# Attention over 8192 keys: weighted sums four score tiles at a time in 32-column tiles, with projections in fours and a ring of eight

## The chip, the cores and the metric

The kernel runs on the 8 cores of one Trainium2 chip. A core has one engine for matmuls (TensorE; PE in the profile, its weight loads PEld), a vector engine (DVE), a scalar engine for activations (ACT), GpSimd (POOL) and SyncE (SP), the last two used here for issuing transfers. Each engine works through its own list in order; semaphores tie the lists together. The metric is device time in microseconds (us) of the slowest core, as the median of several executions.

## The reference

`x` is 2 x 8192 x 1024. Per row it is normalised (`xn`), goes through a latent attention of 16 heads of 64 and through a gated feed-forward, and the product of both is added to `x`:

```python
xn = _layernorm(x)
h = layernorm(xn) * ln_scale + ln_bias
c_q, c_kv = h @ w_down_q.T, h @ w_down_kv.T            # 512 wide
q, k, v = c_q @ w_up_q.T, c_kv @ w_up_k.T, c_kv @ w_up_v.T   # 16 heads of 64
q, k = rope(q), rope(k)
attn = softmax(q k^T / 8) ; s = (attn @ v) @ w_out.T + xn
g = silu(xn @ base_w.T + base_b + 2 * lora(xn, softmax(router)))
x = x + s * g
```

(The listing is shortened; `top_k` in the reference isn't part of its output.)

## The kernel before

Each core computes 2048 query rows of one batch, over all 8192 keys, for all heads. Phase 1 (until about 420 us) normalises, transposes and down-projects. It also builds keys, queries and values of head pair 0. Then comes the attention, eight head pairs `g`, four query chunks `c` of 512 rows (`QC`) each, and 64 key tiles `k` of 128 keys: 2048 steps `i`. Tile `i` holds the scores of 128 keys against 512 queries for both heads of the pair, 128 x 1024 numbers in two PSUM banks. There are two such buffers, `score(i)`, used in turn.

- `qk` (lines 613 to 632): two matmuls, `L628` and `L630`, one for each head, with 64 rows of weights each. They write the scores of tile `i`. Before tile `i` may be written the exponential of tile `i - 2` must have left its buffer (`s_empty`, line 625).
- `exp` (`L1069`, ACT): one activation over 128 x 1024 writes `probs`, a ring of `R = 6` tiles in SBUF. It waits for `qk` (`s_full`), and for the `av` that read the ring's slot.
- `av` (lines 634 to 660): for a pair of tiles, four matmuls `L650` of 64 columns (the values of one head each, accumulated in bank 4), then four matmuls `L659` of 32 columns, which add up the exponentials (bank 5).
- `evac` (DVE): at the end of a chunk both accumulators are copied out; this releases them to the next chunk (`acc_free`). `bc` (`L668`), `rcp` and `aomul` then divide by the sums.

Between these, TensorE builds the next head pair. A chunk of it is `qp` and `kp` (four matmuls of 128 x 512, `L589` and `L585`), `qrot` and `rot` (one matmul, `L601`) and `v` (four parts of four 128 x 128 matmuls, `L609`). The feed-forward (`lm`, `gmt`, `u`, nine matmuls) is spread in the same way, and the output projection (`po`, `L724`, eight matmuls a tile) over the last three chunks. All of these share two PSUM banks, `b0` and `b1`. A result has to be taken from its bank by DVE before the bank is given out again (`take` and `give` in `tensor_program`); `rot` and `qrot` also need what DVE made of `kp` and `qp`.

The order is written out in advance as one list of stages, `ORDER`, from which each engine's program takes its own. `_steps` writes the attention's part: in step `i` it emits `exp(i)`, `qk(i + 2)`, `av` when `k` is odd, then, in steps of even `k`, the next entry of `_pulls(g)`, two parts of the build. `_steps` spreads these evenly over 120 such steps of a head pair. In the last head pair three parts of `po` are emitted in each such step.

Of the kernel before, what the change touches and what calls it, by code (L numbers as in the profile page):

```python
# [17 lines left out]
NG = 8  # L18
NCH = 4
NK = 64  # L20
# [74 lines left out]
    return in_maps  # L95

NT = NG * NCH * NK
R = 6
BANK = {"t0": 0, "t1": 1, "c0": 2, "c1": 3, "c2": 4, "c3": 5, "b0": 6, "b1": 7}
WHERE = {}  # L100
SLOT = {}
# [3 lines left out]
def _use(key, slot):  # L105

    WHERE[key] = slot
# [12 lines left out]
def _parts(key, slot, n):  # L120
    _use(key, slot)
    return [[key + (p,)] for p in range(n)]


def _build_job(g, ch):


    out = []
    if ch < 4:
        out += _parts(("qp", g, ch), "b1", 4)  # L130
    out += _parts(("kp", g, ch), "b0", 4)
    if ch < 4:
        out += _parts(("qrot", g, ch), "b1", 1) + [[]]
    out += _parts(("v", g, ch), "b1", 4)
    out += _parts(("rot", g, ch), "b0", 1)
    return out
# [15 lines left out]
def _pulls(g):  # L152

    out = []
    lo, hi = 64 * g // 7, 64 * (g + 1) // 7
    done = lo
    for ch in range(16):
        job = _build_job(g + 1, ch)  # L160
        job[0] = [("kin", 16 * g + ch + 2)] + job[0]
        if ch == 0 and g < 6:
            job[0] = [("wu", g + 2)] + job[0]
        out += job
        if done < lo + (hi - lo) * (ch + 1) // 16:
            out += _ffn_job(done)
            done += 1
        if len(out) % 2:
            out.append([])
    return [out[i] + out[i + 1] for i in range(0, len(out), 2)]  # L170


def _phase1():
# [47 lines left out]
def _steps():  # L221


    later = {}
    queue = []
    last = "b0"

    def after(step, *stages):
        later.setdefault(step, []).extend(stages)

    for st in (("ffnw",), ("kin", 0), ("kin", 1), ("fxin", 0), ("qk", 0),
               ("qk", 1)):
        yield st
    for i in range(NT):
        g, idx = divmod(i, 256)
        c, k = divmod(idx, NK)
        e = i // NK
        yield ("exp", i)
        if i + 2 < NT:
            yield ("qk", i + 2)  # L240
        if k % 2 and k > 1:
            yield ("av", i // 2)
        if k == 2:
            yield ("av", i // 2 - 1)
        if k == NK - 1:
            yield ("evac", e)
        if k == 4 and e:
            _use(("bc", e - 1), "b0" if last == "b1" else "b1")
            yield ("bc", e - 1)
            for p in range(4):  # L250
                after(i + 1 + p, ("rcp", e - 1, p))
            after(i + 5, ("aomul", e - 1))
            if g == NG - 1 and c:
                after(i + 6, ("po_ready", c - 1))
        if i == 7 * 256:
            yield ("wout",)
            yield ("atin", 0)
            yield ("atin", 1)
            yield ("gein", 0)
            yield ("gein", 1)  # L260
        if idx == 0 and g < NG - 1:
            pulls, slots = _pulls(g), 0
            size = len(pulls)
        if k % 2 == 0 and k not in (2, 4):
            if g < NG - 1:
                slots += 1
                while (size - len(pulls)) * 120 < size * slots:
                    for st in pulls.pop(0):
                        yield st
                        last = WHERE.get(st[:-1], last)  # L270
                        if st[0] == "lm":
                            after(i + 3, ("gex", st[1]))
                            after(i + 5, ("gat", st[1]))
                        if st[0] == "u" and st[3] == 8:
                            for d, what in ((3, "eu"), (5, "es1"),
                                            (6, "rec0"), (7, "rec1"),
                                            (8, "rec2"), (9, "rec3"),
                                            (10, "g"), (11, "xn"),
                                            (12, "xg"), (13, "e")):
                                after(i + d, (what, st[1], st[2]))  # L280
            else:
                for part in queue[:3]:
                    last = WHERE[part[0][:-1]]
                    yield from part
                queue = queue[3:]
        for st in later.pop(i, ()):
            if st[0] == "po_ready":
                queue += _po_parts(st[1])
            else:
                yield st  # L290
    for part in queue:
        yield from part
    e = NT // NK - 1
    _use(("bc", e), "b0")
    yield ("bc", e)
    for p in range(4):
        yield ("rcp", e, p)
    yield ("aomul", e)
    for part in _po_parts(NCH - 1):
        yield from part  # L300
# [23 lines left out]
def build_nc():  # L324
# [63 lines left out]
    ffn_gm = T("ffn_gm", [128, 64], BF16)  # L388
    ffn_gt = T("ffn_gt", [64, 128], BF16)

    AR = 23552
    arena = T("arena", [128, AR], F32)
    ar = arena[:, :]
    arb = ar.bitcast(BF16)
# [59 lines left out]
    def v_res(g):  # L454
        return v1 if g % 2 else v0[:, :]
# [7 lines left out]
    def bank(b):  # L463
        return ps[:, 512 * b:512 * (b + 1)]
# [47 lines left out]
    def prob(i, h):  # L512
        o = 1024 * (i % R) + 512 * h
        return probs[:, o:o + 512]
# [4 lines left out]
    def tensor_program(pe):  # L519
# [8 lines left out]
        for st in ORDER:  # L528
# [104 lines left out]
                          stop=True).then_inc(SEM[f"s_full{s}"], 1)  # L633
            elif kind == "av":
                j = st[1]
                g, idx = divmod(2 * j, 256)
                c, k = divmod(idx, NK)
                if 2 * j + 3 >= NT:
                    pe.wait_ge(SEM["s_empty0"], j + 1)
                    pe.wait_ge(SEM["s_empty1"], j + 1)  # L640
                if j == 0:
                    pe.wait_ge(SEM["empty_c2"], PHASE1_LAST["c2"])
                    pe.wait_ge(SEM["empty_c3"], PHASE1_LAST["c3"])
                if k == 0 and j:
                    pe.wait_ge(SEM["acc_free"], j // 32)
                if idx == 0:
                    pe.wait_ge(*emptied(("v", g, 15)))
                for t in range(2):
                    for h in range(2):
                        pe.matmul(  # L650
                            bank(4)[64 * h:64 * (h + 1), :],
                            v_res(g)[:, 128 * (k + t) + 64 * h:
                                     128 * (k + t) + 64 * (h + 1)],
                            prob(2 * j + t, h), start=(k + t == 0),
                            stop=(k + t == NK - 1))
                for t in range(2):
                    for h in range(2):
                        q = 32 * (2 * t + h)
                        i = pe.matmul(  # L659
                            bank(5)[q:q + 32, :], ones[:, :],  # L660
                            prob(2 * j + t, h), start=(k == 0),
                            stop=(k == NK - 2))
                i.then_inc(SEM["av"], 1)
            elif kind == "bc":
                e = st[1]
# [75 lines left out]
    def vector_program(v):  # L741
# [16 lines left out]
        for st in ORDER:  # L758
# [63 lines left out]
            elif kind in ("rot", "qrot"):  # L822
# [5 lines left out]
                if q:  # L828
                    dst = qt(g, 0, 128, ch)
                    if g >= 2 and ch == 0:  # L830
                        v.wait_ge(SEM["av"], 128 * (g - 1))
                else:
                    dst = k_res(g)[:, 512 * ch:512 * (ch + 1)]
                    if g >= 2 and ch == 0:
                        v.wait_ge(SEM["av"], 128 * (g - 1))
                    elif g == 1 and ch == 0:
                        v.wait_ge(SEM["a_xh"], 64)
                        v.wait_ge(SEM["v_bn"], 64)
                v.tensor_tensor(dst, psum(key), ab(q, 0),  # L839
                                ALU.add).then_inc(emptied(key)[0], 1)  # L840
            elif kind == "v" and st[3] == 3:
# [1 line left out]
                key = st[:3]  # L843
                v.wait_ge(*full(key))
                if g >= 2 and ch == 0:
                    v.wait_ge(SEM["av"], 128 * (g - 1))
                elif g == 1 and ch == 0:
                    v.wait_ge(SEM["a_xh"], 64)
                    v.wait_ge(SEM["v_bn"], 64)
# [10 lines left out]
                                ALU.mult).then_inc(SEM["v_own"], 1)  # L860
            elif kind == "evac":
                e = st[1]
                v.wait_ge(SEM["av"], 32 * (e + 1))
                if e:
                    v.wait_ge(SEM["v_ao"], e)
                v.tensor_copy(av_sb[:, :], bank(4))
# [12 lines left out]
            elif kind == "aomul":  # L879
# [3 lines left out]
                if g < NG - 1:  # L883
                    if e >= 2:
                        v.wait_ge(SEM[f"ao{e % 2}"], 16 * (e // 2))
                    dst = ao_sb[:, 512 * (e % 2):512 * (e % 2 + 1)]
                else:
                    if c >= 2:
                        v.wait_ge(*full(("po", 4 * (c - 2) + 3, 1)))
                    else:  # L890
                        v.wait_ge(SEM["av"], 128 * (NG - 1))
                    dst = at_buf(c)[:, 3584:4096]
                v.tensor_tensor(dst, av_sb[:, :], rec_sb[:, :],
                                ALU.mult).then_inc(SEM["v_ao"], 1)
# [106 lines left out]
    def scalar_program(a):  # L1001
# [15 lines left out]
        for st in ORDER:  # L1017
# [45 lines left out]
            elif kind == "exp":  # L1063
# [1 line left out]
                s = i % 2  # L1065
                a.wait_ge(SEM[f"s_full{s}"], i // 2 + 1)
                if i >= R:
                    a.wait_ge(SEM["av"], (i - R) // 2 + 1)
                a.activation(probs[:, 1024 * (i % R):1024 * (i % R + 1)],  # L1069
                             score(i), AF.Exp,  # L1070
                             scale=0.125).then_inc(SEM[f"s_empty{s}"], 1)
# [13 lines left out]
    def sync_program(sp):  # L1085
        for st in ORDER:
# [54 lines left out]
            elif kind == "atin":  # L1141
                n = st[1]
                if n == 0:
                    sp.wait_ge(SEM["av"], 128 * (NG - 1))
                    sp.wait_ge(SEM["ao0"], 16 * 14)
                    sp.wait_ge(SEM["ao1"], 16 * 14)
                if n >= 2:
# [153 lines left out]
```

## Time and profile before

| | us |
|---|---|
| median of 3 runs | 2599.32 (2596.83 to 2601.43) |
| the profiled execution | 2600.17 |
| span of its slowest core, core 7 | 2598.2 |
| spans of the other cores | 2580.7 to 2594.2 |
| busy on core 7: TensorE, ScalarE, VectorE | 2327.0, 2134.0, 1010.2 |

The busy time of TensorE counts from the start to the modelled end of each matmul, also where a matmul waits for data to pass through the array; the distance between starts in the timeline tells more. Times below are from the start of the span of core 7.

### The profile page before, as it was taken

The page shows a single profiled execution, that of the slowest core. Times are in us where ns is not written, and L with a number is a line of the kernel's source. Part 1 is how long each engine was busy: PE and PEld are TensorE (multiplying, and loading weights), DVE is VectorE, ACT ScalarE, POOL GpSimd, SP SyncE. Part 2 cuts the span into 40 slices and gives each one's busy share as a digit, 9 for nine tenths or more (in the row PEclk, how much of TensorE's full clock was granted, in tenths as well). Part 3 has the DMA queues.
Part 4 walks back from the last instruction along what each step waited for, and adds up shares of the span by engine and source line. Part 5 has one row for each costly group of instructions (what it writes and reads, how often), then busy time and mean ns, then how long its engine had stood idle before and what let it go on. Part 6 is the DMA issues. An engine that isn't in the chain of part 4 may idle for free.

```text
span 2598.2 us, 48769 instructions; the slowest of 8 cores (2580.7 to 2598.2 us)
## 1 busy us (share of the span) xinstructions
PE 2327.0 (90%) x17104; PEld 774.0 (30%) x17104; DVE 1010.2 (39%) x1689; ACT 2134.0 (82%) x2291; POOL 98.8 (4%) x164
## 2 busy tenths in 40 slices
PE   1776657999999999999999999999999999989996
PEld 0333332333323332323233323333333233322222
DVE  3345552343434344443334433443334444422223
ACT  1333335999999999989899989999999999999992
POOL 0000001000000000000000000000000000000000
PEclk9989999999999999999999999999999999999997
DMA  7224437112312231222122212222122122142333
GB/s 193 90 106 154 150 110 157 56 60 68 82 40 79 68 90 47 73 72 56 64 64 92 66 56 64 76 68 54 51 76 80 40 83 68 36 112 74 96 104 113
DMA packets 131593, 213.68 MB, mean 82 GB/s; under 512 B 23136, under 2 KB 90336, under 8 KB 129312
## 3 DMA queue, kind: packets, MB, share of 16 engines
q1 hardware_dynamic: 99200, 158.88, 19.6%
q0 software_dynamic: 31296, 51.55, 7.2%
q8 instruction: 146, 2.39, 0.4%
q14 instruction: 87, 0.71, 0.1%
q10 hardware_dynamic: 864, 0.14, 0.0%
HBM read 178.73 MB, written 41.42 MB: 85 GB/s over the span
## 4 chain that ended last, share of the span: by engine, by line
PE 57%; ACT 27%; issue 9%; DVE 3%; DMA 2%; ACTq 1%; DVEq 0%; POOL 0%; POOLq 0%
ACT probs L1069 24%; PE ps L628 15%; PE ps L650 13%; PE ps L659 8%; PE ps L565 6%; PE ps L609 4%; PE ps L585 3%; ACT arena L1035 3%; PE ps L724 2%; DMA k<-w_dq_t 2%; PE ps L552 2%; PE ps L668 1%; PE ps L700 1%; PE ps L601 1%; DVE rec_sb L878 1%
## 5 line engine op out<-in xcount | busy, mean ns | idle before, releaser
L1069 ACT ACTIVATE probs<-ps 128x1024 bf16<-128x1024 f32 x2048 | 1979.7, 1026 | 142.8 <-PE ps L630 65.7
L628 PE MATMUL ps<-qt_d,arena 64*128 64x512 bf16 x1024 | 394.3, 385 | 34.5 <-ACT probs L1069 33.4
L628 PE MATMUL ps<-qt_d,k 64*128 64x512 bf16 x1024 | 395.3, 386 | 18.5 <-ACT probs L1069 17.0
L659 PE MATMUL ps<-probs,ones 128*32 128x512 bf16 x4096 | 410.1, 391 | 0.0
L630 PE MATMUL ps<-qt_d,k 64*128 64x512 bf16 x1024 | 396.4, 387 | 0.0
L630 PE MATMUL ps<-qt_d,arena 64*128 64x512 bf16 x1024 | 396.3, 387 | 0.0
L650 PE MATMUL ps<-probs,arena 128*64 128x512 bf16 x2048 | 319.5, 392 | 0.6 <-ACT probs L1069 0.6
L650 PE MATMUL ps<-probs,v 128*64 128x512 bf16 x2048 | 320.0, 392 | 0.0
L818 DVE TENSOR_TENSOR ab_buf<-ps,trig_r 128x512 bf16<-128x512 f32 x160 | 110.4, 690 | 398.9 <-PE ps L585 302.3
L659 PEld LDWEIGHTS ps<-probs,ones 128*32 128x32 bf16 x4096 | 105.0, 93 | 423.7 <-issue 423.7
L1047 ACT ACTIVATE ckv_in<-ps,vecs 128x512 bf16<-128x512 f32 x64 | 44.1, 689 | 184.9 <-PE ps L565 184.9
L628 PEld LDWEIGHTS ps<-qt_d,arena 64*128 64x128 bf16 x1024 | 94.5, 92 | 309.8 <-issue 299.4
L628 PEld LDWEIGHTS ps<-qt_d,k 64*128 64x128 bf16 x1024 | 94.5, 92 | 286.1 <-issue 271.8
L609 PE MATMUL ps<-wu_d,ckv_in 128*128 128x128 bf16 x2048 | 159.6, 221 | 15.0 <-DVE qt_d L839 15.0
L565 PE MATMUL ps<-arena 128*128 128x512 bf16 x640 | 168.1, 415 | 0.0
L585 PE MATMUL ps<-ckv_in,wu_d 128*128 128x512 bf16 x512 | 154.9, 385 | 4.7 <-DVE k L839 2.5
L552 PE MATMUL ps<-identb,arena 128*128 128x128 bf16 x512 | 44.1, 236 | 121.3 <-ACT arena L1035 121.2
L609 PEld LDWEIGHTS ps<-wu_d,ckv_in 128*128 128x128 bf16 x2048 | 118.4, 98 | 74.5 <-issue 68.2
L938 DVE SCALAR_TENSOR_TENSOR arena<-ps,st_d,ffn_bias 128x512 f32<-128x512 f32 x32 | 24.0, 751 | 234.5 <-PE ps L709 234.5
L878 DVE RECIPROCAL rec_sb<-rec_sb 128x128 f32<-128x128 f32 x128 | 113.1, 922 | 2.6
L954 DVE RECIPROCAL arena<-arena 128x128 f32<-128x128 f32 x128 | 111.2, 917 | 2.9 <-DVE arena L946 0.5
L820 DVE TENSOR_TENSOR ab_buf<-ps,trig_r 128x512 bf16<-128x512 f32 x160 | 108.9, 680 | 0.0
(94 smaller groups left out, 1683.0 us busy)
## 6 DMA issues: line engine op xcount, KB each, us to landing
ckv_in<-ckv_h SPq DMA_DIRECT2D x112, 512.0 KB, 3.8
arena<-xb SPq DMA_DIRECT2D x80, 512.0 KB, 6.6
trig_r<-trig SPq DMA_DIRECT2D x128, 256.0 KB, 2.6
ge_h<-arena POOLq DMA_DIRECT2D x64, 256.0 KB, 3.2
k<-ge_h SPq DMA_DIRECT2D x16, 1024.0 KB, 6.0
ckv_h<-ckv_in POOLq DMA_DIRECT2D x16, 512.0 KB, 3.4
out<-arena POOLq DMA_DIRECT2D x16, 512.0 KB, 6.8
xnt_h<-arena POOLq DMA_DIRECT2D x4, 1024.0 KB, 7.9
```

The source lines that it names most:

```text
L565: i = pe.matmul(psum(st), w(k)[:, 128 * m:128 * (m + 1)], xhT(cc)[:, 512 * k:512 * (k + 1)], start=(k == 0), stop=(k == 7))
L585: i = pe.matmul(psum(key), wu(g, 0, p), ckv_chunk(g, ch)[:, 512 * p:512 * (p + 1)], start=(p == 0), stop=(p == 3))
L609: i = pe.matmul(psum(key)[:, 128 * j:128 * (j + 1)], ckv_chunk(g, ch)[:, 512 * k + 128 * j: 512 * k + 128 * (j + 1)], wu(g, 1, k), start=( ...
L628: pe.matmul(bank(2 * s), k_res(g)[0:64, 128 * k:128 * (k + 1)], qt(g, 0, 64, c), start=True, stop=True)
L630: pe.matmul(bank(2 * s + 1), k_res(g)[64:128, 128 * k:128 * (k + 1)], qt(g, 64, 128, c), start=True, stop=True).then_inc(SEM[f"s_full{s}"], 1)
L650: pe.matmul(bank(4)[64 * h:64 * (h + 1), :], v_res(g)[:, 128 * (k + t) + 64 * h: 128 * (k + t) + 64 * (h + 1)], prob(2 * j + t, h), start= ...
L659: i = pe.matmul(bank(5)[q:q + 32, :], ones[:, :], prob(2 * j + t, h), start=(k == 0), stop=(k == NK - 2))
L818: v.tensor_tensor(ab(q, 0), psum(key), trig(g, ch, 0), ALU.mult)
L820: v.tensor_tensor(ab(q, 1), psum(key), trig(g, ch, 1), ALU.mult).then_inc(emptied(key)[0], 1)
L878: link(v.reciprocal(rec_sb[:, o], rec_sb[:, o]))
L954: link(v.reciprocal(ffn_r[:, o], ffn_r[:, o]))
L1069: a.activation(probs[:, 1024 * (i % R):1024 * (i % R + 1)], score(i), AF.Exp, scale=0.125).then_inc(SEM[f"s_empty{s}"], 1)
```

## The change

Three edits, and what they entail. First, `av` takes four tiles at once, in each fourth step. Its values are cut into 32 columns, so that it issues 16 matmuls of 32 columns and then 8 for the sums, 24 in one run, where two runs of 4 and 4 stood before. Of the 32 columns, four matmuls go to the four quarters of bank 4. Second, `_groups` packs the build's parts up to four to a step (a group ends earlier where its PSUM bank would be needed again), emitted in each fourth step, two steps after `av`; `po` goes in sixes. `evac` moves from the last step of a chunk to the first of the next, behind the last `av`, and `bc` from `k = 4` to `k = 6`. Third, the ring of exponentials has eight tiles; the arena shrinks to make room. Waits on the count of `av` are halved to match.

```diff
-R = 6
+R = 8
+LAST_PART = {"kp": 3, "qp": 3, "v": 3, "rot": 0, "qrot": 0, "lm": 0,
+             "gmt": 0, "u": 8, "po": 7}
...
+def _groups(parts):
+    groups, closed = [[]], set()
+    for part in parts:
+        keys = [(st, st[:-1]) for st in part if st[:-1] in WHERE]
+        if not keys:
+            groups[-1] += part
+            continue
+        st, key = keys[0]
+        slot = WHERE[key]
+        first = st[-1] == 0
+        made = {"rot": "kp", "qrot": "qp"}.get(st[0])
+        here = sum(1 for q in groups[-1] if q[:-1] in WHERE)
+        if here == 4 or first and slot in closed or \
+                made and (made,) + key[1:] in closed:
+            groups.append([])
+            closed = set()
+        groups[-1] += part
+        if st[-1] == LAST_PART[st[0]]:
+            closed |= {slot, key}
+    return groups
...
-        if k % 2 and k > 1:
-            yield ("av", i // 2)
-        if k == 2:
-            yield ("av", i // 2 - 1)
-        if k == NK - 1:
-            yield ("evac", e)
-        if k == 4 and e:
+        if k % 4 == 0 and i:
+            yield ("av", i // 4 - 1)
+        if k == 0 and e:
+            yield ("evac", e - 1)
+        if k == 6 and e:
...
-        if k % 2 == 0 and k not in (2, 4):
+        if k % 4 == 2 and not (k == 6 and e):
...
-                while (size - len(pulls)) * 120 < size * slots:
+                while pulls and (size - len(pulls)) * 60 < size * slots:
...
-                for part in queue[:3]:
+                for part in queue[:6]:
...
-                for t in range(2):
+                for t in range(4):
+                    for q in range(4):
+                        pe.matmul(
+                            bank(4)[32 * q:32 * (q + 1), :],
+                            v_res(g)[:, 128 * (k + t) + 32 * q:
+                                     128 * (k + t) + 32 * (q + 1)],
+                            prob(4 * j + t, q // 2), start=(k + t == 0),
+                            stop=(k + t == NK - 1))
+                for t in range(4):
                     for h in range(2):
-                        pe.matmul(
-                            bank(4)[64 * h:64 * (h + 1), :],
-                            v_res(g)[:, 128 * (k + t) + 64 * h:
-                                     128 * (k + t) + 64 * (h + 1)],
-                            prob(2 * j + t, h), start=(k + t == 0),
-                            stop=(k + t == NK - 1))
-                for t in range(2):
-                    for h in range(2):
-                        q = 32 * (2 * t + h)
+                        q = 32 * (2 * (t % 2) + h)
                         i = pe.matmul(
                             bank(5)[q:q + 32, :], ones[:, :],
-                            prob(2 * j + t, h), start=(k == 0),
-                            stop=(k == NK - 2))
+                            prob(4 * j + t, h), start=(k + t < 2),
+                            stop=(k + t >= NK - 2))
                 i.then_inc(SEM["av"], 1)
...
-                    a.wait_ge(SEM["av"], (i - R) // 2 + 1)
+                    a.wait_ge(SEM["av"], (i - R) // 4 + 1)
```

What this does to TensorE's list, first in the part of a head pair that carries a full load of build parts. `L628` and `L630` (after: `L653` and `L655`) are the two matmuls of `qk`; `L650` (`L675`) and `L659` (`L684`) are `av` and its sums; `L609` is the build of the values, `L610` of the keys. Before:

```order
L628 MATMUL ps<-qt_d,arena 128x512
L630 MATMUL ps<-qt_d,arena 128x512
L650 MATMUL ps<-probs,arena 64x512 x4
L659 MATMUL ps<-probs,ones 32x512 x4
L628 MATMUL ps<-qt_d,arena 128x512
L630 MATMUL ps<-qt_d,arena 128x512
L609 MATMUL ps<-wu_d,ckv_in 128x128 x8
L628 MATMUL ps<-qt_d,arena 128x512
L630 MATMUL ps<-qt_d,arena 128x512
```

And of the change, the same place in a head pair:

```order
L653 MATMUL ps<-qt_d,arena 128x512
L655 MATMUL ps<-qt_d,arena 128x512
L675 MATMUL ps<-probs,arena 32x512 x16
L684 MATMUL ps<-probs,ones 32x512 x8
L653 MATMUL ps<-qt_d,arena 128x512
L655 MATMUL ps<-qt_d,arena 128x512
L653 MATMUL ps<-qt_d,arena 128x512
L655 MATMUL ps<-qt_d,arena 128x512
L610 MATMUL ps<-ckv_in,wu_d 128x512 x4
L653 MATMUL ps<-qt_d,arena 128x512
L655 MATMUL ps<-qt_d,arena 128x512
```

Between two `qk` there stood 4 and 4 matmuls, and now 16 and 8; in exchange two `qk` follow each other with nothing between them, once behind `av` and once behind the build.

The second place is the output projection in the last head pair (`L724`, after `L749`). Before:

```order
L650 MATMUL ps<-probs,arena 64x512 x4
L659 MATMUL ps<-probs,ones 32x512 x4
L628 MATMUL ps<-qt_d,arena 128x512
L630 MATMUL ps<-qt_d,arena 128x512
L724 MATMUL ps<-arena,v 128x512 x3
```

And of the change:

```order
L675 MATMUL ps<-probs,arena 32x512 x16
L684 MATMUL ps<-probs,ones 32x512 x8
L653 MATMUL ps<-qt_d,arena 128x512
L655 MATMUL ps<-qt_d,arena 128x512
L653 MATMUL ps<-qt_d,arena 128x512
L655 MATMUL ps<-qt_d,arena 128x512
L749 MATMUL ps<-arena,v 128x512 x6
```

Three matmuls of the projection stood behind every second `qk`; now six stand behind every fourth.

## Rows read from the trace of the kernel before

**Rows 1.** The page: busy time by engine, and the granted clock in 40 slices.
```profile
PE 2327.0 (90%) x17104; PEld 774.0 (30%) x17104; DVE 1010.2 (39%) x1689; ACT 2134.0 (82%) x2291; POOL 98.8 (4%) x164
PEclk9989999999999999999999999999999999999997
```

**Rows 2.** The exponentials, L1069, by stretch: us, ACT busy (count), clock, DMA share, GB/s.
```profile
419.50:2281.80 1862.30, 1727.00 (x1792) 0.99 0.23 68
2281.80:2344.28 62.48, 60.74 (x64) 1.00 0.40 108
2344.28:2414.05 69.77, 63.91 (x64) 1.00 0.29 87
```

**Rows 3.** Timeline of TensorE with build parts: start, us, engine, line, operation, count.
```profile
1000.75 0.39 PE L628 MATMUL ps<-qt_d,k 64*128 64x512 bf16 x1
...
1001.07 0.14 PEld L650 LDWEIGHTS ps<-probs,v 128*64 128x64 bf16 x4 [0.23 <-issue]
1001.07 0.62 PE L650 MATMUL ps<-probs,v 128*64 128x512 bf16 x4
...
1001.62 0.40 PE L659 MATMUL ps<-probs,ones 128*32 128x512 bf16 x4
1001.95 0.39 PE L628 MATMUL ps<-qt_d,k 64*128 64x512 bf16 x1
...
1002.28 0.61 PE L589 MATMUL ps<-cq_keep,wu_d 128*128 128x512 bf16 x2
1002.81 0.39 PE L628 MATMUL ps<-qt_d,k 64*128 64x512 bf16 x1
```

**Rows 4.** Timeline of TensorE in the chunk without build parts, about 2302 us.
```profile
2302.13 0.37 PE L628 MATMUL ps<-qt_d,arena 64*128 64x512 bf16 x1 [0.24 <-ACT probs L1069]
...
2302.45 0.62 PE L650 MATMUL ps<-probs,arena 128*64 128x512 bf16 x4
...
2303.00 0.40 PE L659 MATMUL ps<-probs,ones 128*32 128x512 bf16 x4
...
2303.33 0.39 PE L628 MATMUL ps<-qt_d,arena 64*128 64x512 bf16 x1
2304.13 0.37 PE L628 MATMUL ps<-qt_d,arena 64*128 64x512 bf16 x1 [0.41 <-ACT probs L1069]
2305.34 0.39 PE L628 MATMUL ps<-qt_d,arena 64*128 64x512 bf16 x1
2305.97 0.37 PE L628 MATMUL ps<-qt_d,arena 64*128 64x512 bf16 x1 [0.24 <-ACT probs L1069]
```

**Rows 5.** Timeline of ScalarE in the same stretch, three exponentials in turn.
```profile
2302.97 1.02 ACT L1069 ACTIVATE probs<-ps 128x1024 bf16<-128x1024 f32 x1
2303.88 1.02 ACT L1069 ACTIVATE probs<-ps 128x1024 bf16<-128x1024 f32 x1
2304.80 1.02 ACT L1069 ACTIVATE probs<-ps 128x1024 bf16<-128x1024 f32 x1
```

**Rows 6.** Timeline of TensorE with output projection, about 2376 us.
```profile
2376.52 0.82 PE L724 MATMUL ps<-arena,v 128*128 128x512 bf16 x3
...
2377.27 0.39 PE L628 MATMUL ps<-qt_d,arena 64*128 64x512 bf16 x1
...
2378.80 0.82 PE L724 MATMUL ps<-arena,v 128*128 128x512 bf16 x3
```

**Rows 7.** Timeline of the first steps of the attention.
```profile
419.59 2.86 ACT L1069 ACTIVATE probs<-ps 128x1024 bf16<-128x1024 f32 x3 [5.45 <-PE ps L630]
...
428.43 1.01 PE L589 MATMUL ps<-cq_keep,wu_d 128*128 128x512 bf16 x2 [7.28 <-DMA wu_d<-w_uq_t]
...
430.08 1.94 ACT L1069 ACTIVATE probs<-ps 128x1024 bf16<-128x1024 f32 x2 [7.63 <-PE ps L630]
```

**Rows 8.** TensorE's waits for DVE (500 to 2540 us), and the longest, in the timeline.
```profile
PE ps L609 <- DVE qt_d L839: 7.0, 6, 2.5
...
1506.99 1.01 PE L609 MATMUL ps<-wu_d,ckv_in 128*128 128x128 bf16 x8 [2.54 <-DVE qt_d L839]
```

**Rows 9.** Groups by line: DVE's copy of an accumulator, and its reciprocal.
```profile
L878 DVE RECIPROCAL rec_sb<-rec_sb 128x128 f32<-128x128 f32 x128 | 113.1, 922 | 2.6
...
L866 DVE COPY av_sb<-ps 128x512 f32<-128x512 f32 x32 | 22.1, 691 | 143.2 <-PE ps L659 143.2
```

More of the change, by code:

```diff
@@ L132, in _build_job @@
     if ch < 4:
-        out += _parts(("qrot", g, ch), "b1", 1) + [[]]
+        out += _parts(("qrot", g, ch), "b1", 1)
     out += _parts(("v", g, ch), "b1", 4)
@@ L167, in _pulls @@
             done += 1
-        if len(out) % 2:
-            out.append([])
-    return [out[i] + out[i + 1] for i in range(0, len(out), 2)]
+    return _groups(out)
+def _groups(parts):
[18 more added lines that the diff above has]
+    return groups
 def _phase1():
@@ L281, in _steps @@
             else:
-                for part in queue[:3]:
+                for part in queue[:6]:
                     last = WHERE[part[0][:-1]]
                     yield from part
-                queue = queue[3:]
+                queue = queue[6:]
         for st in later.pop(i, ()):
@@ L293, in _steps @@
     e = NT // NK - 1
+    yield ("av", NT // 4 - 1)
+    yield ("evac", e)
     _use(("bc", e), "b0")
@@ L389, in build_nc @@
     ffn_gt = T("ffn_gt", [64, 128], BF16)
-    AR = 23552
+    AR = 22528
     arena = T("arena", [128, AR], F32)
@@ L635, in tensor_program @@
                 j = st[1]
-                g, idx = divmod(2 * j, 256)
+                g, idx = divmod(4 * j, 256)
                 c, k = divmod(idx, NK)
-                if 2 * j + 3 >= NT:
-                    pe.wait_ge(SEM["s_empty0"], j + 1)
-                    pe.wait_ge(SEM["s_empty1"], j + 1)
+                if 4 * j + 4 == NT:
+                    pe.wait_ge(SEM["s_empty0"], NT // 2)
+                    pe.wait_ge(SEM["s_empty1"], NT // 2)
                 if j == 0:
@@ L644, in tensor_program @@
                 if k == 0 and j:
-                    pe.wait_ge(SEM["acc_free"], j // 32)
+                    pe.wait_ge(SEM["acc_free"], j // 16)
                 if idx == 0:
                     pe.wait_ge(*emptied(("v", g, 15)))
-                for t in range(2):
-                    for h in range(2):
-                        pe.matmul(
-                            bank(4)[64 * h:64 * (h + 1), :],
-                            v_res(g)[:, 128 * (k + t) + 64 * h:
-                                     128 * (k + t) + 64 * (h + 1)],
-                            prob(2 * j + t, h), start=(k + t == 0),
-                            stop=(k + t == NK - 1))
-                for t in range(2):
-                    for h in range(2):
-                        q = 32 * (2 * t + h)
+                for t in range(4):
[7 more added lines that the diff above has]
+                for t in range(4):
+                    for h in range(2):
+                        q = 32 * (2 * (t % 2) + h)
                         i = pe.matmul(
                             bank(5)[q:q + 32, :], ones[:, :],
-                            prob(2 * j + t, h), start=(k == 0),
-                            stop=(k == NK - 2))
+                            prob(4 * j + t, h), start=(k + t < 2),
+                            stop=(k + t >= NK - 2))
                 i.then_inc(SEM["av"], 1)
@@ L830, in vector_program @@
                     if g >= 2 and ch == 0:
-                        v.wait_ge(SEM["av"], 128 * (g - 1))
+                        v.wait_ge(SEM["av"], 64 * (g - 1))
                 else:
@@ L834, in vector_program @@
                     if g >= 2 and ch == 0:
-                        v.wait_ge(SEM["av"], 128 * (g - 1))
+                        v.wait_ge(SEM["av"], 64 * (g - 1))
                     elif g == 1 and ch == 0:
@@ L845, in vector_program @@
                 if g >= 2 and ch == 0:
-                    v.wait_ge(SEM["av"], 128 * (g - 1))
+                    v.wait_ge(SEM["av"], 64 * (g - 1))
                 elif g == 1 and ch == 0:
@@ L862, in vector_program @@
                 e = st[1]
-                v.wait_ge(SEM["av"], 32 * (e + 1))
+                v.wait_ge(SEM["av"], 16 * (e + 1))
                 if e:
@@ L890, in vector_program @@
                     else:
-                        v.wait_ge(SEM["av"], 128 * (NG - 1))
+                        v.wait_ge(SEM["av"], 64 * (NG - 1))
                     dst = at_buf(c)[:, 3584:4096]
@@ L1143, in sync_program @@
                 if n == 0:
-                    sp.wait_ge(SEM["av"], 128 * (NG - 1))
+                    sp.wait_ge(SEM["av"], 64 * (NG - 1))
                     sp.wait_ge(SEM["ao0"], 16 * 14)
```

## The prediction

> **What bounds the kernel now.** I read the page first. TensorE is busy 90% and ScalarE 82% of the span, VectorE 39%, and the clock is at its full level in nearly every slice [rows 1]. So the bound lies between TensorE and ScalarE, and their totals can't tell which. The exponentials by stretch can [rows 2]: the 1792 of head pairs 0 to 6 take 1862.3 us, 1.039 us each or 4.157 for four; the chunk without any build part takes 62.48 us, 3.905 for four; a chunk with output projection 69.77, or 4.36.
>
> Then I read the timelines. With build parts, two tiles take 2.06 us (1000.75 to 1002.81), so four take 4.12, and TensorE has no wait of its own in them [rows 3]. Its blocks, from start to start: `qk` 0.32, two batches of the values 0.55, one batch of the sums 0.33, `qk` 0.33, two build matmuls 0.53. A batch is the matmuls that run side by side in different columns. Three projection matmuls take 0.75 [rows 6] and two build matmuls 0.53, so one of 512 columns more costs 0.22. A block of one takes 0.32 or 0.33, so each change from one shape of tile to another costs 0.10 to 0.11 on top. Ten such changes fall on four tiles.
>
> Without build parts TensorE does wait, before `qk`, for an exponential [rows 4], and yet four tiles take 3.84 us (2302.13 to 2305.97) while an exponential follows the one before in 0.91 or 0.92 [rows 5], 3.68 for four. Neither engine is full. What bounds here is a chain through both, because there are two score buffers and TensorE works in order:
>
> - `qk` at 2302.13, then `av`, then the next `qk` at 2303.33: 1.20
> - from that `qk` to its exponential, at 2303.88: 0.55
> - to the exponential after it, 2304.80: 0.92
> - from there to the `qk` that may overwrite its buffer, 2305.97: 1.17
>
> The sum is 3.84, exactly the time of four tiles. This is what the reader should take from [rows 4, 5], because the change works on the first link.
>
> **The change, part by part.** *One run of `av` for four tiles.* The matmuls' streamed work is the same: four batches for values and two for sums, for four tiles. The extra matmuls lie side by side. Against a pair's `av`, the run has three batches more and one change of shape fewer: from `qk` to the `qk` behind it 1.20 + 3 x 0.22 - 0.11 = 1.75. The trace has no second batch of 32-column tiles behind a first. From below a batch there costs 0.21, the build's 0.22 less rounding; from above 0.33, what the only 32-column batch takes with its change of shape, were each to pay as the first does [rows 3]. I take 0.22, because the 64-column batches already follow each other at that price (0.55 = 2 x 0.22 + 0.11).
>
> *The chain with that link.* The order rows show the group: `qk`, `av`, `qk`, `qk`, build, `qk`. Let the first `qk` start at 0, its exponential at 0.67 (0.92 behind the one before). The second `qk` starts at 1.75, its exponential at 2.30. The third `qk` could start at 0.67 + 1.17 = 1.84, but the engine is free only at 1.75 + 0.22 = 1.97; its exponential must follow the last, 2.30 + 0.92 = 3.22. Behind it come four build matmuls, 0.32 + 0.75 + 0.22 = 1.29, to 3.26; the fourth `qk` has to wait for 2.30 + 1.17 = 3.47, and its exponential starts at 4.14. The first `qk` of the next group waits for 3.22 + 1.17 = 4.39. So a group of four takes **4.39 us**: 1.75 + 0.55 + 0.92 + 1.17. That is the old chain of 3.84 with 0.55 added, and it holds with build parts or without: the saving of six changes of shape (6 x 0.105 = 0.63 of TensorE's 4.12) falls into the wait before `qk`.
>
> *Build in fours.* The build ended 0.21 us before its `qk` may start, so it is off the path. That cover, the chain through `av`, lasts until the build block passes 1.5 us; then only the exponential behind it moves, which has another 0.1. A projection block of six, 0.32 + 0.75 + 3 x 0.22 = 1.73, puts the fourth `qk` at 3.70 and its exponential at 4.25; the next group's first `qk` is still released at 4.39, by the exponential before, and its exponential, at 4.25 + 0.92 = 5.17 instead of 5.06, releases a `qk` for which the engine isn't free any sooner. It costs nothing there. Some steps of head pairs 2, 3 and 6 hold two groups, up to eight parts (four matmuls or 0.88 more); the recurrence above lets them through in the same way. I put their waits on DVE at 2 us in all, against 7.0 us of such waits now [rows 8].
>
> *Ring of eight.* The third exponential of a group is the first to overwrite a tile that the group's predecessor in `av` read; `av` ends near 2.2, the exponential starts at 3.22, so the ring costs nothing. With 1 us less in hand it would. *`evac` a step later.* The last `av` of a chunk ends near 2.2; two copies of 0.69 [rows 9] end near 3.6; the next `av` wants the banks at 4.39 + 0.32 = 4.71. DVE may be in a reciprocal of 0.92 [rows 9] and still be in time. Zero, at most 1 us at each of 31 boundaries. *`bc` at k = 6* stands where a build block would stand, and costs nothing. Waits with halved counts, the arena and the transfers behind them: zero; no transfer is added, and SP and POOL keep their stages in the same order.
>
> *Sum, against the profiled execution's 2600.17.* In head pairs 0 to 6 the first exponentials run before the build's weights land (428.43) [rows 7]. Now four build matmuls stand there in place of two, but two tiles more are done before it: exponential 5 starts at about 430.9, 11.3 after the first. The other 1787 at 4.39 / 4 = 1.0975 take 1961.2. That is 1972.5 against 1862.3 [rows 2]: +110.2. The chunk without build: 16 x 4.39 = 70.2 against 62.5: +7.8. Three chunks with projection: 70.2 against 69.8: +1.4 together. The last `av` covers four tiles, behind the last exponential: +0.6. Waits on DVE: +2. Together +122, or 2722 for the profiled execution, whose own time stands 0.85 above the median of the runs before. **Forecast 2721 us.**
>
> **A rule against the row.** The trace has the weights of four 64-column matmuls loaded in 0.14 us, from 1001.07, beside the first matmuls, and both batches done in 0.55 [rows 3]: the second load is hidden. The Trainium skill, "TensorE: Matmul & The Clock Gate", Part 3, says that a weight load overlaps matmuls in flight only when its row group differs. All of `av`'s loads use all rows, so by that rule none would be hidden. The row disagrees for 64 columns, and no row shows it for a run of six batches; I go by the row.
>
> **The rivals.** *1. The chain doesn't bind, and the saved changes of shape count.* It ends faster. The place is the `qk` behind `av`. If the run of six batches took less, or an exponential had its buffer freed sooner, TensorE would need 4.12 - 0.63 = 3.49 us for four tiles, under ScalarE's 3.68, and the kernel would fall to the pace of the present chunk without build, 3.84: 448 x (4.157 - 3.84) = 142 us off, and 3 x (69.8 - 61.4) = 25 in the projection's chunks, so 2433. It decides at 4.157 - 2.64 = 1.52 us from `qk` to `qk` across `av`; under that the kernel is faster. For it speaks that TensorE has no wait with build parts [rows 3]. Against it: in the chunk without build TensorE had time to spare and the four links still made 3.84 [rows 4, 5]. The Trainium skill, "TensorEngine Tiling (Array Packing)", Tiling Modes, says that a change of tiling mode drains the engine. By that rule alone fewer changes make the kernel faster, as in this rival; the 0.10 to 0.11 agree with it, and my sum has them.
>
> *2. Each 32-column batch pays like the first*, 0.33 in place of 0.22, since its weights can't be loaded beside the last. Then the link is 0.32 + 6 x 0.33 = 2.30, a group 4.94, and 511 x 0.55 = 281 us come on top: 3002. The rule on weight loads gives this rival, nearly. Against it stands the second batch of 64 columns.
>
> *3. TensorE's clock.* After a wait of 2.54 us, eight `L609` took 1.01 us [rows 8] at the lower level. Without build parts TensorE would now wait 1.2 us at once (from about 2.2 to 3.47), more than the 0.41 shown [rows 4]. If the clock fell there, the run of `av` would take 1.4 more in 16 groups and perhaps 10 others: 36 us, 2757. *4. `evac` comes late* at each boundary: 31 x 1, so 2752.
>
> **How the numbers follow.** The chain reproduces a stretch that it was not needed for, so it gets most: 0.74 for the forecast, 0.05 for rival 3 and 0.05 for rival 4, 0.04 for rival 2, 0.10 for rival 1 and 0.02 for a link that lands by chance near 1.52. The forecast's own bounds: links read 0.02 short and a batch at 0.21 make a group 4.31, 41 us less, 2680; a batch at 0.24, as the loads of four tiles might make it, adds 6 x 0.02 a group, 61 us, 2782. The range 2675 to 2780 takes in these and rivals 3 and 4. What a measurement of this kernel can tell from no change is about 0.2%, 5 us. Faster by more than that 0.10, within it 0.02, slower 0.88.
>
> **What would show it.** In the profile after, the chain of waits should run through the exponentials and `qk`, the exponentials should start at gaps that repeat every four and sum to 4.39, with build parts and without, and the waits of `qk` for the exponential should grow from rare to one or two a group. The first batch to the last of `av` should stand 0.22 apart. I am wrong if `qk` to `qk` across `av` isn't 1.75, if TensorE has no wait before the first `qk` of a group, or if the chunk without build keeps its 62.5 us.

## The result and the profile after

The changed kernel is slower, by a factor of 1.0468 (95% interval 1.0442 to 1.0493): runs of 2719.7 and 2721.3 us against a median of 2598.75 for the kernel before. Two more runs, 2846.9 and 2871.3, in which a die ran at a lower clock, are left out of the ratio but count in the median over all four, 2784.

The page of the slowest core, core 1, has the busy time and the granted clock in 40 slices, and the group of the exponentials:

```profile
PE 2118.9 (78%) x21200; PEld 851.1 (31%) x21200; DVE 1013.0 (37%) x1689; ACT 2097.5 (77%) x2291; POOL 98.8 (4%) x164
PEclk9999998999999999999999999999999999989998
L1094 ACT ACTIVATE probs<-ps 128x1024 bf16<-128x1024 f32 x2048 | 1944.5, 1027 | 304.2 <-PE ps L655 299.9
```

The group of the exponentials before, on core 7:

```profile
L1069 ACT ACTIVATE probs<-ps 128x1024 bf16<-128x1024 f32 x2048 | 1979.7, 1026 | 142.8 <-PE ps L630 65.7 <-issue 1.2
```

Against [rows 1], TensorE is busy 208 us less, and the slowest core takes 120 us more; ScalarE waits for TensorE's scores 299.9 us where it waited 65.7. The list of waits of TensorE (us in total, times, longest) between 420 and 2680 us says the same of the other side:

```profile
PE ps L653 <- ACT probs L1094: 351.6, 673, 1.1
PE ps L614 <- DMA wu_d<-w_uq_t: 5.7, 1, 5.7
PE ps L693 <- DVE den_sb L892: 1.6, 1, 1.6
...
PE ps L705 <- DVE v L875: 0.8, 1, 0.8
PE ps L626 <- DVE ab_buf L845: 0.8, 1, 0.8
```

The same of the kernel before, over 500 to 2540 us:

```profile
PE ps L628 <- ACT probs L1069: 47.3, 152, 0.8
```

So `qk` waited 47.3 us for exponentials, and now waits 351.6. Both engines now wait for each other. How they do is seen in one group of four tiles, in the timeline of core 1 (start, us; in the middle of head pair 4):

```profile
1572.78 0.37 PE L653 MATMUL ps<-qt_d,k 64*128 64x512 bf16 x1 [0.52 <-ACT probs L1094]
...
1573.10 0.55 PEld L675 LDWEIGHTS ps<-probs,v 128*32 128x32 bf16 x16 [0.23 <-issue]
1573.10 1.05 PE L675 MATMUL ps<-probs,v 128*32 128x512 bf16 x16
...
1573.76 0.32 PEld L684 LDWEIGHTS ps<-probs,ones 128*32 128x32 bf16 x8
1573.98 0.60 PE L684 MATMUL ps<-probs,ones 128*32 128x512 bf16 x8
1574.51 0.09 PEld L653 LDWEIGHTS ps<-qt_d,k 64*128 64x128 bf16 x1 [0.42 <-issue]
...
1574.51 0.39 PE L653 MATMUL ps<-qt_d,k 64*128 64x512 bf16 x1
...
1574.74 0.38 PE L653 MATMUL ps<-qt_d,k 64*128 64x512 bf16 x1
...
1576.23 0.37 PE L653 MATMUL ps<-qt_d,k 64*128 64x512 bf16 x1 [0.57 <-ACT probs L1094]
...
1577.14 0.37 PE L653 MATMUL ps<-qt_d,k 64*128 64x512 bf16 x1 [0.52 <-ACT probs L1094]
```

And ScalarE beside it, three exponentials:

```profile
1572.52 1.03 ACT L1094 ACTIVATE probs<-ps 128x1024 bf16<-128x1024 f32 x1
...
1575.06 1.02 ACT L1094 ACTIVATE probs<-ps 128x1024 bf16<-128x1024 f32 x1 [0.59 <-PE ps L655]
1575.98 1.02 ACT L1094 ACTIVATE probs<-ps 128x1024 bf16<-128x1024 f32 x1
```

`qk` at 1572.78, `av`, `qk` at 1574.51: 1.73. Its exponential at 1575.06: 0.55, after ScalarE stood idle 0.59. The next at 1575.98: 0.92. The `qk` at 1577.14, 1.16 later, opens the next group. The group takes 4.36; over all groups of four the median is 4.36 too. The four batches of the values take 0.88 from 1573.10 to 1573.98, 0.22 each, and the 24 weight loads lie beside them.

The stretches of [rows 2], now on the same core 7 (us, ACT busy, clock, DMA share, GB/s):

```profile
419.00:2388.10 1969.10, 1699.62 (x1792) 1.00 0.23 65
2388.10:2460.50 72.40, 60.53 (x65) 0.95 0.35 93
2460.50:2531.70 71.20, 61.41 (x65) 0.98 0.30 91
2531.70:2602.90 71.20, 61.36 (x65) 0.98 0.33 100
2602.90:2672.90 70.00, 61.60 (x65) 1.00 0.34 106
```

Head pairs 0 to 6 took 1862.3 and take 1969.1, the chunk without build parts 62.5 and now 72.4. The three projection chunks took 69.8, 70.1 and 69.9, and now 71.2, 71.2 and 70.0.

### The profile page after: what moved, and what is told of

Same layout as the page of the kernel before. It is cut to its first block, busy times and chain, and to the rows that moved or that the text cites. A ratio compares the mean times of both kernels' runs of the same rounds, so it can differ in the third digit from the quotient of the medians.

```text
span 2718.1 us, 56959 instructions; the slowest of 8 cores (2705.4 to 2718.1 us)
## 1 busy us (share of the span) xinstructions
PE 2118.9 (78%) x21200; PEld 851.1 (31%) x21200; DVE 1013.0 (37%) x1689; ACT 2097.5 (77%) x2291; POOL 98.8 (4%) x164
## 4 chain that ended last, share of the span: by engine, by line
PE 47%; ACT 27%; issue 21%; DMA 2%; DVE 1%; ACTq 1%; POOL 0%; DVEq 0%; POOLq 0%
ACT probs L1094 23%; PE ps L675 17%; PE ps L653 13%; PE ps L684 8%; PE ps L590 6%; ACT arena L1060 3%; DMA k<-w_dq_t 2%; PE ps L577 2%; ACT arena L1107 1%; PE ps L749 1%; PE ps L655 1%; ACTq L1093 1%; DMA wu_d<-w_uq_t 0%; PE ps L634 0%; DMA out<-arena 0%
## 5 line engine op out<-in xcount | busy, mean ns | idle before, releaser
L1094 ACT ACTIVATE probs<-ps 128x1024 bf16<-128x1024 f32 x2048 | 1944.5, 1027 | 304.2 <-PE ps L655 299.9
L653 PE MATMUL ps<-qt_d,arena 64*128 64x512 bf16 x1024 | 355.1, 381 | 196.0 <-ACT probs L1094 180.9
L653 PE MATMUL ps<-qt_d,k 64*128 64x512 bf16 x1024 | 351.4, 378 | 190.9 <-ACT probs L1094 172.5
L655 PE MATMUL ps<-qt_d,arena 64*128 64x512 bf16 x1024 | 362.0, 388 | 0.0
L655 PE MATMUL ps<-qt_d,k 64*128 64x512 bf16 x1024 | 358.5, 385 | 0.0
L684 PE MATMUL ps<-probs,ones 128*32 128x512 bf16 x4096 | 314.4, 384 | 0.0
L675 PE MATMUL ps<-probs,arena 128*32 128x512 bf16 x4096 | 273.7, 388 | 1.3 <-ACT probs L1094 1.3
L675 PE MATMUL ps<-probs,v 128*32 128x512 bf16 x4096 | 269.5, 383 | 0.0
L843 DVE TENSOR_TENSOR ab_buf<-ps,trig_r 128x512 bf16<-128x512 f32 x160 | 110.3, 690 | 421.3 <-PE ps L610 329.2
L653 PEld LDWEIGHTS ps<-qt_d,arena 64*128 64x128 bf16 x1024 | 90.9, 93 | 486.8 <-issue 482.1
L653 PEld LDWEIGHTS ps<-qt_d,k 64*128 64x128 bf16 x1024 | 90.8, 93 | 468.4 <-issue 464.2
L634 PE MATMUL ps<-wu_d,ckv_in 128*128 128x128 bf16 x2048 | 143.8, 220 | 8.0 <-DVE qt_d L864 8.0
L684 PEld LDWEIGHTS ps<-probs,ones 128*32 128x32 bf16 x4096 | 110.8, 98 | 114.4 <-issue 5.2
L610 PE MATMUL ps<-ckv_in,wu_d 128*128 128x512 bf16 x512 | 142.1, 382 | 1.5 <-DVE k L864 1.5
L675 PEld LDWEIGHTS ps<-probs,arena 128*32 128x32 bf16 x4096 | 86.6, 96 | 117.0 <-issue 62.4
L675 PEld LDWEIGHTS ps<-probs,v 128*32 128x32 bf16 x4096 | 85.9, 96 | 115.2 <-issue 59.7
```

The costliest lines, as they stand in the source:

```text
L610: i = pe.matmul(psum(key), wu(g, 0, p), ckv_chunk(g, ch)[:, 512 * p:512 * (p + 1)], start=(p == 0), stop=(p == 3))
L634: i = pe.matmul(psum(key)[:, 128 * j:128 * (j + 1)], ckv_chunk(g, ch)[:, 512 * k + 128 * j: 512 * k + 128 * (j + 1)], wu(g, 1, k), start=( ...
L653: pe.matmul(bank(2 * s), k_res(g)[0:64, 128 * k:128 * (k + 1)], qt(g, 0, 64, c), start=True, stop=True)
L655: pe.matmul(bank(2 * s + 1), k_res(g)[64:128, 128 * k:128 * (k + 1)], qt(g, 64, 128, c), start=True, stop=True).then_inc(SEM[f"s_full{s}"], 1)
L675: pe.matmul(bank(4)[32 * q:32 * (q + 1), :], v_res(g)[:, 128 * (k + t) + 32 * q: 128 * (k + t) + 32 * (q + 1)], prob(4 * j + t, q // 2), s ...
L684: i = pe.matmul(bank(5)[q:q + 32, :], ones[:, :], prob(4 * j + t, h), start=(k + t < 2), stop=(k + t >= NK - 2))
```

## The experiments

The theory: two score buffers and two engines that work in order make chains, and the longest link from `qk` to `qk` sets the pace. The rivals: the number of changes of shape sets it; the many small matmuls and their weight loads do; TensorE's total work does. Each experiment was timed beside the kernel before; its time in us is the ratio times 2599.

### The parts of the change, one at a time

**32-column tiles alone**, in the kernel before, where `av` stays a run for two tiles:

```diff
                 for t in range(2):
-                    for h in range(2):
-                        pe.matmul(
-                            bank(4)[64 * h:64 * (h + 1), :],
...
+                    for q in range(4):
+                        pe.matmul(
+                            bank(4)[32 * q:32 * (q + 1), :],
+                            v_res(g)[:, 128 * (k + t) + 32 * q:
+                                     128 * (k + t) + 32 * (q + 1)],
+                            prob(2 * j + t, q // 2), start=(k + t == 0),
+                            stop=(k + t == NK - 1))
```

> Only the 32-column tiles, in the kernel before: av stays a run for two tiles, with 8 matmuls of 32 columns for the values and 4 for the sums. Theory (chain through two score buffers, links 1.73 or 1.20 across av, 0.54, 0.92, 1.17): the link across av falls from 1.20 to 1.10, the change of shape between values and sums is gone. With build parts TensorE itself bounds, 4.12 less 2 x 0.105 = 3.91 for four tiles; without, the chain gives 3.73. In all about 2500 us (2480 to 2525). Rival (the 32-column tiles themselves are what costs, by their doubled number of matmuls and weight loads): no faster than before, 2600 or more.

Measured: ratio 0.9638 (0.9622 to 0.9655), **2505 us**. Only the variant of it with the longer ring, below, is as fast. The timeline of TensorE on its slowest core:

```profile
1477.49 0.37 PE L628 MATMUL ps<-qt_d,k 64*128 64x512 bf16 x1
...
1477.81 0.61 PE L650 MATMUL ps<-probs,v 128*32 128x512 bf16 x8
1478.25 0.39 PE L659 MATMUL ps<-probs,ones 128*32 128x512 bf16 x4
1478.57 0.39 PE L628 MATMUL ps<-qt_d,k 64*128 64x512 bf16 x1
...
1478.89 0.62 PE L609 MATMUL ps<-wu_d,ckv_in 128*128 128x128 bf16 x8
1479.45 0.39 PE L628 MATMUL ps<-qt_d,k 64*128 64x512 bf16 x1
```

The values take 0.44 to the sums, not 0.55 as in [rows 3], since no change of shape stands between them; `qk` to `qk` is 1.08 and two tiles take 1.96 where they took 2.06. Twice the matmuls and weight loads cost nothing that shows. No wait for an exponential is marked in these rows: here TensorE itself sets the pace.

**Build in fours alone**, in the kernel before (`_groups`, `LAST_PART`, steps with `k % 4 == 2`, projection in sixes, `bc` at `k = 6`; the rest as before):

```diff
-        if k % 2 == 0 and k not in (2, 4):
+        if k % 4 == 2 and not (k == 6 and e):
...
-                for part in queue[:3]:
+                for part in queue[:6]:
```

> Only the build steps in fours (projection in sixes), in the kernel before: av stays as it was, in pairs with 64-column tiles. Theory: the build block of four makes a link of 1.29 from qk to qk, each four tiles, between two av links of 1.20; four tiles take 4.1 to 4.25 although two changes of shape fewer are made, in all 2600 to 2660 us. Rival (time goes with the number of changes of shape): 8 instead of 10 for four tiles, 4.12 less 0.21 = 3.91, in all about 2505.

Measured: 1.0222 (1.0198 to 1.0247), **2657 us**. Slower although two changes of shape fewer are made. Here the timeline shows a second kind of chain (`qk` of TensorE, then the exponentials of ScalarE from 1547.60 on, merged):

```profile
1544.56 0.39 PE L653 MATMUL ps<-qt_d,k 64*128 64x512 bf16 x1
1544.88 0.39 PE L626 MATMUL ps<-ab_buf,mrott 128*128 128x512 bf16 x1
1545.11 0.81 PE L614 MATMUL ps<-cq_keep,wu_d 128*128 128x512 bf16 x3
1545.85 0.39 PE L653 MATMUL ps<-qt_d,k 64*128 64x512 bf16 x1
...
1547.05 0.39 PE L653 MATMUL ps<-qt_d,k 64*128 64x512 bf16 x1
...
1548.77 0.39 PE L653 MATMUL ps<-qt_d,k 64*128 64x512 bf16 x1
```

```profile
1547.60 2.85 ACT L1094 ACTIVATE probs<-ps 128x1024 bf16<-128x1024 f32 x3 [0.18 <-PE ps L655]
```

Build block 1.29, `av` 1.20, to the exponential 0.55, and from that one at once to the `qk` two tiles on, 1.17: 4.21 from 1544.56 to 1548.77, again four tiles; the median is 4.23. Two long links in turn bound as one very long one does.

**Both of these** in the kernel before, so that only the run of `av` over four tiles, with `evac` behind it, and the ring are missing (the two diffs above together):

> Both of these in the kernel before, so everything of the change but the run of av over four tiles and the ring. Theory: av links 1.10, build link 1.29, about 4.0 to 4.13 for four tiles, in all 2550 to 2600 us, slower than the 32-column tiles alone. Rival (changes of shape): 6 for four tiles, 3.70, held at the pace of the chunk without build, about 2440, the fastest of all.

Measured: 1.000 (0.999 to 1.0011), **2600 us**, at the upper edge of what was expected. The second chain, 1.29 + 1.08 + 0.55 + 1.17 = 4.09, takes back all that the tiles gave; the median of four tiles is 4.12. From here to the changed kernel are another 121 us.

### The run of `av` over four tiles

**The changed kernel with one `qk` moved**, between the values and the sums (`evac` one step later, behind the sums):

```diff
         if k % 4 == 0 and i:
             yield ("av", i // 4 - 1)
+        if k % 4 == 1 and i > 1:
+            yield ("sm", i // 4 - 1)
-        if k == 0 and e:
+        if k == 1 and e:
             yield ("evac", e - 1)
...
```

> The changed kernel with one qk moved: between the four-tile run of the values (16 matmuls) and the run of the sums (8 matmuls). Same matmuls, two more changes of shape for four tiles. Theory: the longest link falls from 1.73 to 1.30 (values alone), the chain from 4.36 to about 4.0, in all 2535 us (2505 to 2570). Rival (weights of 32-column tiles, or the work itself, is what costs): as slow as the changed kernel or slower, 2720 to 2830.

Measured: 0.9794 (0.977 to 0.9817), **2545 us**: 175 less than the changed kernel, with the same matmuls and two more changes of shape a group. The timeline of TensorE:

```profile
1487.65 0.37 PE L656 MATMUL ps<-qt_d,k 64*128 64x512 bf16 x1
...
1487.98 1.05 PE L678 MATMUL ps<-probs,v 128*32 128x512 bf16 x16
1488.96 0.39 PE L656 MATMUL ps<-qt_d,k 64*128 64x512 bf16 x1
...
1489.28 0.61 PE L690 MATMUL ps<-probs,ones 128*32 128x512 bf16 x8
1489.82 0.39 PE L656 MATMUL ps<-qt_d,k 64*128 64x512 bf16 x1
```

The longest link is 1.31; with 0.55 + 0.92 + 1.17 that is 3.95, and the median of four tiles is 3.96.

**The changed kernel with 64-column tiles for the values**:

```diff
-                    for q in range(4):
+                    for h in range(2):
                         pe.matmul(
-                            bank(4)[32 * q:32 * (q + 1), :],
+                            bank(4)[64 * h:64 * (h + 1), :],
...
```

> The changed kernel with the values in 64-column tiles again (8 matmuls for four tiles in place of 16, four batches as before), still one run of av for four tiles. Theory: a change of shape comes back inside the longest link, 0.11 to 0.12 for four tiles, in all 2720 + 60 = 2780 us (2770 to 2790). Rival (the 16 small matmuls with their weight loads are what costs): faster than the changed kernel, under 2700.

Measured: 1.0714 (1.0694 to 1.0734), **2785 us**, 64 more than the changed kernel. The change of shape inside the link is worth 4.483 - 4.362 = 0.12 a group by the medians, 62 us over 512.

### One matmul, in two places

A matmul of `qk` issued twice in each group of four, either in the `qk` behind `av` (`i % 4 == 3`) or in the one behind the build block (`i % 4 == 1`):

```diff
-                pe.matmul(bank(2 * s), k_res(g)[0:64, 128 * k:128 * (k + 1)],
-                          qt(g, 0, 64, c), start=True, stop=True)
+                for _ in range(2 if i % 4 == 3 else 1):
+                    pe.matmul(bank(2 * s),
+                              k_res(g)[0:64, 128 * k:128 * (k + 1)],
+                              qt(g, 0, 64, c), start=True, stop=True)
```

Behind `av`:

> The changed kernel with one matmul more for four tiles: the first matmul of the qk that stands behind av is issued twice (same result, 0.22 us of TensorE, 512 times). Theory (chain): the extra matmul lies on the longest link, four tiles take 4.36 + 0.22 = 4.58, in all 2720 + 110 = 2830 us (2815 to 2840). Rival (TensorE's total work or instruction count sets the time): the same rise as in dup_build.

Behind the build block:

> The same extra matmul in the changed kernel, also 512 times, but in the qk that stands behind the build block. Theory (chain): that link is 1.29 and may grow to 1.5 free of charge; four tiles stay at 4.36 outside the projection's chunks and take at most 0.10 more in their 30 groups; in all 2720 to 2730 us. Rival (total work): 2830, as in dup_av.

Measured: behind `av` 1.095 (1.0934 to 1.0966), **2846 us**; behind the build 1.046 (1.0445 to 1.0476), **2719 us**, 1 under the expected range and the same as without it. So 512 matmuls more, 0.22 each, cost 125 us in one place and nothing in the other. In the changed kernel this leaves the theory of total work, and that of instruction counts, nothing to stand on. The medians of four tiles are 4.58 and 4.36. Behind `av`, the link from `qk` to `qk` is still 1.73. The 0.22 lies in the next link of the same chain, from the `qk` to its exponential, 0.76 where it was 0.55 (TensorE, then ScalarE):

```profile
1605.12 0.39 PE L654 MATMUL ps<-qt_d,k 64*128 64x512 bf16 x1
...
1605.88 1.02 ACT L1096 ACTIVATE probs<-ps 128x1024 bf16<-128x1024 f32 x1 [0.80 <-PE ps L657]
```

The first kernel lies 6 above the expected range, and its stretches say why: head pairs 0 to 6, then the chunk without build, of its slowest core (us, clock, DMA share, GB/s):

```profile
414.00:2480.80 2066.80, 0.99 0.22 62
2480.80:2569.90 89.10, 0.77 0.30 76
```

and the same of the kernel with the matmul behind the build:

```profile
418.60:2389.90 1971.30, 1.00 0.23 65
2389.90:2459.70 69.80, 1.00 0.37 97
```

In the first stretch the extra matmul adds 98 us to the changed kernel's 1968.4 (447 x 0.22). In the second, TensorE's granted clock was 0.77 and the chunk took 89.1, against 76.6 in the changed kernel on its slowest core: 12.5 more, of which 16 times 0.22, 3.5, are the matmul.

### The ring

**32-column tiles in pairs, with the ring of eight** (`R = 8`, `AR = 22528`, nothing else):

> The kernel before with 32-column tiles in pairs and, besides, the ring of eight tiles of exponentials. Theory: no exponential waits for the ring in either, so the same as 32-column tiles alone, 2505 us within 5. Rival (the ring of six holds ScalarE back now that TensorE is faster): 2490 or less.

Measured: a single run, 2502.6 us, so without an interval. The median of four tiles is 3.887 in this kernel as in the one with the ring of six. The ring gives nothing here. No run takes the ring alone out of the changed kernel.

## Why the prediction was right, and where it was off

**What bounds.** The reading of [rows 4, 5] as a chain of four links held, but not for the reason given there. That the four add up to "exactly the time of four tiles" shows nothing: each begins where the last one ends, so they add up whatever bounds the kernel. (And 3.84 is a single group; the mean of that chunk is 3.905 [rows 2].) What bears the reading out is that three of the links have kept their length in the changed kernel, 0.55, 0.92 and 1.16, while the first moved to 1.73, where 1.75 was forecast, and took the group to 4.36. The two extra matmuls, one on the chain and one off it, show the chain and don't only agree with it.

**The run of `av`.** Three more batches at 0.22 and one change of shape less were the forecast; the batches stand 0.22 apart with all their weight loads hidden, and the change of shape is worth 0.12. Here too the rows go against the rule. The Trainium skill ("TensorE: Matmul & The Clock Gate", Part 3) says that loads overlap matmuls in flight only in another row group; these tiles all use the same 128 rows, and their loads overlap. The same part of the Trainium skill also has loads into a background weight buffer pulled ahead of matmuls in flight, which the prediction left out, and the trace agrees with that. Rival 2 would have needed 4.94 a group.

**Rival 1**, the saved changes of shape, is real as a price and fell into the wait: TensorE is busy 208 us less and waits more. The Trainium skill's rule that a change of tiling mode drains the engine ("TensorEngine Tiling (Array Packing)", Tiling Modes) agrees with the 0.11 that 32-column tiles in pairs save in each pair of tiles. There, where TensorE itself was the bound in most of the kernel, the kernel becomes 94 us faster.

**The sum.** Head pairs 0 to 6: forecast +110.2, measured +106.8, since the group is 4.36 and not 4.39. The mean is 4.38, because 13 of the 445 groups take 0.3 to 1.3 more, 7 us in all; I had put 2, for waits on DVE. Core 1, whose rows are shown here, has 7 us too. Two groups with a wait of 0.8 for DVE make 1.8 of it, so that term was sized well. The rest stood at nothing: a long block of build and feed-forward parts (1.0, at 2199 us; the recurrence was said to let such blocks through), one group at the lower clock (1.2), one of 0.4, and eight of 0.28 in which an exponential starts 0.82 after its `qk` in place of 0.55:

```profile
1149.54 0.39 PE L653 MATMUL ps<-qt_d,k 64*128 64x512 bf16 x1
...
1150.36 2.85 ACT L1094 ACTIVATE probs<-ps 128x1024 bf16<-128x1024 f32 x3 [0.87 <-PE ps L655]
```

No run shows why it starts late there. The first five exponentials took 12.8, not 11.3. The chunk without build: +7.8 forecast, +9.9 on core 7 and more on core 1. The projection's chunks: +1.4 forecast, +2.7 measured. Behind the last exponential's start the span goes on for 45.3 us before and 42.7 now on core 7, where +0.6 was forecast; this tail differs by more than that between the cores of one kernel. Core 7 went from 2598.2 to 2714.6, +116 against the +122 forecast; that the time came out at 2720 against 2721 owes something to errors of both signs.

**Rival 3** was given 0.05 as if it were another outcome, and came in part. On core 1, where the fall was largest, the chunk without build took 76.6 us at a granted clock of 0.89 in place of 70.2. These are the rows of core 1, head pairs 0 to 6 first:

```profile
412.90:2381.30 1968.40, 1699.63 (x1792) 1.00 0.25 65
2381.30:2457.85 76.55, 60.56 (x65) 0.89 0.37 88
```

Five groups there took 1.1 to 1.5 us more. In one of them the clock fell to the lower level in the run of `av`, whose values took 1.71 where the row at 1573.10 has 1.05:

```profile
2417.75 1.71 PE L675 MATMUL ps<-probs,arena 128*32 128x512 bf16 x16
```

The fall should have been a term of the sum, of 2 to 7 us by core, not a case of its own at 36. Rival 4 didn't come: the only wait for a copy of an accumulator in the list of waits is one of 1.6 us, that of the last `bc` behind the last `evac`.

**Build in fours.** "It costs nothing" holds behind the cover that the text named, the chain through `av`: there even one matmul more was free. (No run has the long `av` with the build left in twos.) By itself it costs 58 us. The prediction looked at the chain through one long link; the one through two links in turn, 4.21 with [rows 3]'s `av` and a build block, it did not see. In the changed kernel that chain is 1.29 + 0.22 + 0.55 + 1.17 = 3.23 and harmless.

## What to carry to other kernels

Where two engines hand a few buffers back and forth in fixed order, write down the links (release to start, start to result, result to release). That they sum to the period between two events proves nothing, since intervals in a row always do. Take each link's length from a place where nothing else held up its end, see whether the same lengths give the period of another stretch, and then lengthen one link by a known amount. A batch that saves work on one of them lengthens a link, and pays only while every chain, through one long block or two short ones, stays under the engines' own pace. Here narrower tiles in the old rhythm gave 3.6%, and the change that puts the same tiles in longer runs cost 4.7%.

## What the runs showed of the hardware that was not expected

The clock of a stretch moved with work that costs nothing in itself. In the chunk without build parts the granted clock was between 0.89 and 0.95 on the eight cores of the changed kernel, and the chunk took 72.0 to 76.6 us. With one matmul more behind the place of the build block it was 1.00 on all eight, and 69.8 us. With the same matmul behind `av` it was 0.77 to 0.84, and 84.9 to 89.1 us; with 64-column tiles 0.91 to 0.95, and 74.3 to 77.7 us. Core 5 of the first two (us, ACT busy, clock, DMA share, GB/s):

```profile
2375.70:2447.88 72.18, 60.59 (x66) 0.95 0.34 94
...
2389.00:2458.80 69.80, 61.79 (x66) 1.00 0.36 97
```

In each group of that chunk TensorE waits twice before it runs `av`: 1.11 and 0.52 us in the changed kernel, 1.11 and 0.33 with the matmul more. So the single long wait that rival 3 named doesn't decide alone. These are single profiles of each kernel, and what decides between the levels stays open.
